# Attention on a negated adjacency, with z accumulated in place, a contiguous head operand and an OR pass on VectorE

**Trace summary.** The page is one execution under the profiler, slowest core; times in us unless marked ns, Lnnn a source line. Parts: engine busy times, 40 slices in busy tenths (PEclk is TensorE's granted clock), DMA queues, the critical chain, the costliest instruction groups (busy, mean ns, idle before and its releaser), DMA issues.

```text
span 714.6 us, 17165 instructions
## 1 busy us (share of the span) xinstructions
PE 669.9 (94%) x7127; PEld 552.0 (77%) x7127; DVE 531.8 (74%) x889; ACT 523.5 (73%) x744; POOL 220.1 (31%) x237
## 2 busy tenths in 40 slices
PE   4547999999999999999999999999999999999995
PEld 4447998998999999999999999999984444444443
DVE  2999989999998999899899899989877011111104
ACT  2799999999989989999998999999632232222232
POOL 4014523557547419408434141440511000000000
PEclk9968999999999999999999999999999999999999
DMA  8979999419609706903940110000015022444001
GB/s 177 100 154 210 106 194 145 46 49 195 70 2 230 80 4 194 108 12 122 144 47 18 44 17 1 2 10 23 2 48 218 16 69 108 147 148 142 6 16 30
DMA packets 47464, 61.70 MB, mean 86 GB/s; under 512 B 22944, under 2 KB 40992, under 8 KB 44960
## 3 DMA queue, kind: packets, MB, share of 16 engines
q0 software_dynamic: 18432, 16.79, 25.2%
q1 hardware_dynamic: 28768, 43.73, 19.9%
q10 hardware_dynamic: 192, 0.13, 0.1%
HBM read 94.11 MB, written 16.84 MB: 155 GB/s over the span
## 4 chain that ended last, share of the span: by engine, by line
PE 76%; ACT 20%; issue 1%; DVE 1%; DMA 1%; SPq 0%; DVEq 0%; ACTq 0%
PE ps L638 26%; PE ps L648 24%; ACT ring L787 17%; PE ps L683 16%; PE ps L665 5%; PE ps L673 2%; PE ps L576 1%; ACT parts L794 1%; DMA xs<-in_x_dram 1%; PE ps L554 1%; ACT parts L821 0%; PE ps L593 0%; PE ps L719 0%; PE ps L725 0%; ACT s_all L783 0%
## 5 line engine op out<-in xcount | busy, mean ns | idle before, releaser
L787 ACT ACTIVATE ring<-s_all,dbig 128x512 fp8e4<-128x512 f32 x589 | 431.2, 857 | 24.3 <-PE ps L638 24.3
L638 PE MATMUL ps<-parts,ring 128*128 128x132 f16 x4096 | 415.2, 223 | 24.8 <-DVE ring L1160 22.5
L648 PE MATMUL ps<-parts,maskT 128*128 128x260 f16 (+1 forms) x2048 | 387.2, 270 | 0.0
L638 PEld LDWEIGHTS ps<-parts,ring 128*128 128x128 fp8e4 x4096 | 323.9, 98 | 50.9 <-issue 25.7
L1178 DVE TENSOR_SCALAR ring<-s_all,dneg 128x512 uint8<-128x512 f32 x435 | 227.3, 619 | 14.3 <-PE ps L638 14.2
L648 PEld LDWEIGHTS ps<-parts,maskT 128*128 128x128 fp8e4 x2048 | 162.4, 98 | 0.0
L1160 DVE TENSOR_TENSOR ring<-ring,maskT 128x2048 int32<-128x2048 int32 x64 | 149.7, 2341 | 3.2 <-ACT ring L787 3.2
L492 POOL DMA_DIRECT2D mask<-in_adj_dram x128 | 79.7, 638 | 65.1 <-DMA mask<-in_L_gnn_x_dram 24.0
L1289 DVE TENSOR_TENSOR sums<-ps,xs 128x512 f32<-128x512 f32 x7 | 4.8, 692 | 119.5 <-PE ps L673 119.5
L683 PE MATMUL ps<-maskT,mask 128*128 128x512 fp8e4 x384 | 90.0, 387 | 0.0
L683 PEld LDWEIGHTS ps<-maskT,mask 128*128 128x128 f16 x384 | 36.8, 96 | 52.9 <-issue 8.0
(11 more groups left out here) (133 smaller groups left out, 365.4 us busy)
## 6 DMA issues: line engine op xcount, KB each, us to landing
mask<-in_adj_dram POOLq DMA_DIRECT2D x128, 128.0 KB, 13.7
mask_words<-maskT SPq DMA_DIRECT2D x6, 2048.0 KB, 7.4
maskT<-mask_words SPq DMA_DIRECT2D x4, 2048.0 KB, 8.5
s_all<-s_rows SPq DMA_DIRECT2D x7, 1024.0 KB, 9.3
ring<-mask_words SPq DMA_DIRECT2D x2, 2048.0 KB, 10.6
xs<-in_x_dram SPq DMA_DIRECT2D x8, 256.0 KB, 6.8
mask<-in_L_gnn_x_dram SPq DMA_DIRECT2D x4, 512.0 KB, 7.9
x_sums<-x_turned_sums SPq DMA_DIRECT2D x128, 16.0 KB, 3.3
```

What stands on the lines that cost most here:

```text
L638: mm = pe.matmul(ps[:, bank, at:at + HB], ringf8[:, c % RING, h, cols, k], head_parts[:, c * K + k, h], start=(c == 0 and k == 0 and (h == ...
L648: mm = pe.matmul(ps[:, 2 * t + 1, HB:HB + width], maskTf8[:, par, c, cols, k], z_x2_part[:, c * K + k, r, 0:width], start=False, stop=done ...
L787: return act.activation(ringf8[:, c % RING, h, :, k], s_all[:, par, h, :], ACT.Relu, bias=dbig[:, c * K + k, h:h + 1], scale=STEP_GAIN, sa ...
```

**Old kernel.**

| what | value |
|---|---|
| median of 3 runs | 716.37 us (716.34 to 716.73) |
| profiled execution, its own time | 716.45 us |
| its span in the trace | 714.6 us, granted clock 0.981 |
| busy: TensorE matmul, weight load | 669.9 us (94%), 552.0 us (77%) |
| busy: VectorE, ScalarE, GpSimd | 531.8 us (74%), 523.5 us (73%), 220.1 us (31%) |
| chain of waits that ended last | PE 76%, ACT 20%, DVE 1%, DMA 1% |
| L1028, transpositions of the adjacency on VectorE | 32, mean 1231 ns, idle before them 0.1 us in all |
| L1133, VectorE's copies out of PSUM, 392 columns | 32, mean 563 ns |
| L310, one of GpSimd's sums | 29, mean 846 ns |

**Reference program.**

```python
hp = (h @ W).reshape(n, H, FH)
s = jnp.einsum('nhf,hf->hn', hp, a_src)
d = jnp.einsum('nhf,hf->hn', hp, a_dst)
e = jax.nn.leaky_relu(s[:, :, None] + d[:, None, :], ALPHA)
e = jnp.where(adj[None, :, :] > 0, e, -jnp.inf)
attn = jax.nn.softmax(e, axis=2)
out = jnp.einsum('hij,jhf->ihf', attn, hp).reshape(n, H * FH)
return jax.nn.elu(out)
...
# second layer, twice (x1 = the first layer's result, x2 an input):
ax = adj @ x
h = ax + (1.0 + eps[0]) * ax
for i in range(L):
    h = jax.nn.relu(h @ W[i].T + b[i])
```

**Patch.** The adjacency bytes hold −1 in fp8 in place of 1. After a transposition, VectorE ORs the sign bit into every byte, 1024 words for a tile. The sign does not survive the AND with the comparisons' byte, and the plain adjacency times z is added, negated, onto the heads' z columns in PSUM (positive z less all z), so that the separate z columns and GpSimd's subtraction go away. The layout of parts changes: a head's 132 operand columns lie in one run, where they lay in four of 33. For each tile and block there were six matmuls (four of 132 columns, two of 260); now there are seven: four of 132, one of 198 (three heads' z columns, operand and PSUM in three runs of 66), one of 194 (the fourth head's z columns with x2's high part) and one of 128 (x2's low part). In the first four chunks of stage 0 the sixth has 66 columns and the seventh is left out. VectorE copies 260 columns out of PSUM for a tile where it copied 392.

```diff
-MASK_ONE = 1.0
+MASK_ONE = -1.0
+MASK_SIGNS = -0x7F7F7F80
...
-        parts = sb("parts", [P, NT, 2, 2 * H * G + F], F16)
+        parts = sb("parts", [P, NT, H * HB + 2 * F], F16)
...
-        group_parts = parts[:, :, :, 0:2 * H * G].rearrange("p t r (q n) -> p t r q n", q=2)
-        head_parts = parts[:, :, :, 0:2 * H * G].rearrange("p t r (q h g) -> p t h q r g", q=2, h=H)
...
+        group_parts = parts[:, :, 0:H * HB].rearrange("p t (h q r g) -> p t r q h g", h=H, q=2, r=2)
+        head_parts = parts[:, :, 0:H * HB].rearrange("p t (h n) -> p t h n", h=H)
...
-            settle(eng.tensor_tensor(full[:, t0:t1, :, 2, :], az[:, t0:t1], full[:, t0:t1, :, 2, :],
-                                     ALU.subtract))
...
-                                     full[:, t0:t1, :, 2, :], ALU.add)
+                                     full[:, t0:t1, :, 2, :], ALU.subtract)
...
-                            width = H * G if first and c < X2_FROM else H * G + F
-                            for r in range(2):
-                                mm = pe.matmul(ps[:, 2 * t + 1, HB:HB + width],
-                                               maskTf8[:, par, c, cols, k],
-                                               z_x2_part[:, c * K + k, r, 0:width],
+                            neighbours = maskTf8[:, par, c, cols, k]
+                            pe.matmul(ps[:, 2 * t, 0:BANK0].rearrange("p (h n) -> p h n", n=HB)[:, :, HZ:HB],
+                                      neighbours, head_parts[:, c * K + k, 0:3, HZ:HB],
+                                      start=False, stop=done, skip_group_check=True)
+                            width = HZ if first and c < X2_FROM else HZ + F
+                            mm = pe.matmul(ps[:, 2 * t + 1, HZ:HZ + width], neighbours,
+                                           parts[:, c * K + k, H * HB - HZ:H * HB - HZ + width],
+                                           start=False, stop=done, skip_group_check=True)
+                            if width > HZ:
+                                mm = pe.matmul(ps[:, 2 * t + 1, HB:HB + F], neighbours,
+                                               x2part[:, 1, c * K + k, :],
                                                start=False, stop=done, skip_group_check=True)
...
-                ).then_inc(turned, 1)
+                ).then_inc(turned_words, 1)
+                dve.wait_ge(turned_words, n * K + (t + 1))
+                dve.tensor_scalar(maskT[:, par, :, t * P:(t + 1) * P], maskT[:, par, :, t * P:(t + 1) * P],
+                                  MASK_SIGNS, None, ALU.bitwise_or).then_inc(turned, 1)
```

More of the change, by code:

```diff
@@ L60, in gat_gin_resnorm_kernel @@
     HB = 4 * G
-    AZ = H * HB
-    AX = AZ + H * G
+    HZ = 2 * G
+    AX = H * HB
     ACC = AX + F
@@ L114, in gat_gin_resnorm_kernel @@
         x2_turned_sums = sb("x2_turned_sums", [P, K * F], F32)
+        vz_all = sb("vz_all", [P, 2, 2, NT, H], F32)
         third_part = sb("third_part", [P, GROUP * H * G], F32)
         ps = ctx.enter_context(nc.psum_tensor("ps", [P, 8, 512], F32))
-        group_parts = parts[:, :, :, 0:2 * H * G].rearrange("p t r (q n) -> p t r q n", q=2)
-        head_parts = parts[:, :, :, 0:2 * H * G].rearrange("p t r (q h g) -> p t h q r g", q=2, h=H)
-        z_x2_part = parts[:, :, :, H * G:2 * H * G + F]
-        x2part = parts[:, :, :, 2 * H * G:2 * H * G + F].rearrange("p t r f -> p r t f")
-        flat_parts = parts[:].rearrange("p t r n -> p (t r n)").bitcast(F32)
+        group_parts = parts[:, :, 0:H * HB].rearrange("p t (h q r g) -> p t r q h g", h=H, q=2, r=2)
+        head_parts = parts[:, :, 0:H * HB].rearrange("p t (h n) -> p t h n", h=H)
+        x2part = parts[:, :, H * HB:H * HB + 2 * F].rearrange("p t (r f) -> p r t f", r=2)
+        flat_parts = parts[:].rearrange("p t n -> p (t n)").bitcast(F32)
         xT = mask[:, K:2 * K, :].rearrange("p s j -> p (s j)").bitcast(F32)
@@ L132, in gat_gin_resnorm_kernel @@
         a_all = flat_sums[:, F:F + H * 2 * FH].rearrange("p (h f) -> p h f", h=H)
-        vz = flat_sums[:, ACC * K - 2 * NT * H:ACC * K].rearrange("p (q t h) -> p q t h", q=2, h=H)
-        vz_den = flat_sums[:, ACC * K - 4 * NT * H:ACC * K - 2 * NT * H].rearrange(
-            "p (q t h) -> p q t h", q=2, h=H)
+        vz, vz_den = vz_all[:, 0], vz_all[:, 1]
         own = F + H * 2 * FH
@@ L210, in gat_gin_resnorm_kernel @@
         second_ready = sem("second_ready")
+        turned_words = sem("turned_words")
         turned = sem("turned")
@@ L300, in gat_gin_resnorm_kernel @@
         full = sums[:, :, 0:H * HB].rearrange("p t (h q g) -> p t h q g", h=H, q=4)
-        az = sums[:, :, AZ:AX].rearrange("p t (h g) -> p t h g", h=H)
         g_out = full[:, :, :, 1, 0:FH]
@@ L505, in combine @@
             def combine(n, tiles=tuple(range(K))):
-                base = n * 5
+                base = n * 4
                 made = [0]
@@ L610, in add_x2 @@
                 for q in range(2):
-                    mm = pe.matmul(ps[:, 2 * t + 1, HB + H * G:HB + H * G + F],
+                    mm = pe.matmul(ps[:, 2 * t + 1, HB:HB + F],
                                    maskTf8[:, par, c, t * P:(t + 1) * P, k], x2part[:, q, c * K + k, :],
```

**Estimate beforehand.** From about 80 to 530 us the attention stages were taken as bound by TensorE, VectorE close behind. The sum 716.4 − 4.6 + 6.2, plus half a microsecond for late stages, gave 718.5 us, range 711 to 729.

**After the run.** The kernel needs nearly the same time, 0.41% more.

The changed kernel took 719.05 us (median of 20, 716.32 to 721.54), the kernel before 716.14 us (median of 20): ratio 1.0041, 95% interval 1.0032 to 1.0050, or 2.9 us slower. The profiled execution took 721.54 us, the slowest of the 20, with a span of 718.5 us (the third longest) at a granted clock of 0.976, so its trace shows the losses larger than the median does. In the changed kernel the head matmuls are L635, the three that follow L644, L648 and L652, the OR pass L1036, VectorE's copies out of PSUM L1139.

The account below looks back on a forecast made before the run.

Parts of the forecast that it names:

- The price of the pass: New pass on VectorE: 0.5 ns an element, about 0.7 us for 1024 words, 0.8 with its wait.
- The opening: Before the first stage, where VectorE runs without a gap: the new passes add 3.2 us.
- Stages 0 and 1: From 110 to 180 us VectorE idles 1.1 us and TensorE already lacks 2.3: the pass adds 3 us.
- Late stages: VectorE's 3.2 us idle in 70 just takes the passes; half a microsecond lost where VectorE falls behind.
- TensorE's saving: Matmuls for each tile and k: 6 ns less of about 463, 0.77 us a stage, 4.6 us over stages 2 to 7.

**Why the prediction was right, and which terms were off.**

The forecast was 718.5 us, slower by about 2.1; measured were 719.05 us, slower by 2.9. The direction and the cause came out. That the time came out so closely is in part luck: five terms of the sum were off, and their errors nearly cancelled.

The main cause of the slower time is the new OR pass on VectorE. Without it the changed kernel took 714.08 us, 2.0 us faster than the kernel before; with it, 2.9 us slower. So the pass costs 4.9 us, what the clock takes behind its wait included, and everything else in the change gains 2.0. The pass added alone to the old kernel cost 7.7 us.

- *The price of the pass.* Forecast about 0.7 us for 1024 words, from 128 and 256 elements of like operations; the trace shows 704 ns. The Trainium skill, "VectorE: DVE Perf Modes", section "The perf-mode tier table (the rule you actually need)", gives a one-input pass over fp32 in SBUF twice the rate of a two-input one, and 1227 ns for 2048 elements. The trace goes the same way for int32: 704 ns for 1024 words, against 2382 ns for the two-input AND over 2048.
- *The opening, forecast +3.2 us: four passes of 0.8 each, with a wait.* The mechanism held at a smaller size, as the wait beside a pass came to next to nothing (1.1 us for all 32). TensorE waited 20.0 us for its first masked chunk, before 17.5, so 2.5 us longer; the traces of the other kernels have the same 20.0 us with these four passes and the same 17.5 without. The first head matmul moved from 45.7 to 48.5 us, 2.8. Leaving out only these four passes brought the kernel to 716.41 us, 2.6 less by ratios.
- *Stages 0 and 1, forecast +3, as VectorE had little to spare there.* The step held, and TensorE's wait at the start of stage 2 rose from 0.77 to 3.52 us. But stage 2 began 4.1 us late in all, and less the 2.8 of the opening that is 1.3 us net, for a shorter wait at stage 1 and TensorE's quicker matmuls, which the forecast counted from stage 2 on alone, give some back.
- *Late stages, forecast to take the pass in VectorE's idle time, with half a microsecond of loss.* They took it whole: VectorE rose from 66.75 to 69.62 us of 70, and 1070 matmuls passed from 250 to 320 us with the pass as without. The forecast set 3.2 us of idle time in 70 against the passes of one stage; a stage lasts 59.25 us, so that its share was 2.75. It was still enough.
- *TensorE's saving, forecast 6 ns for each tile and block, 4.6 us in stages 2 to 7.* Mis-sized: 3.6 ns (462.9 to 459.3), 0.46 us a stage, 2.8 us in six. What came out smaller is the heads: a head matmul of 132 columns fell by 1.9 ns on average (60.7 to 58.8), not 2.7. The other columns, in three matmuls for two, took 3.9 ns more (220.0 to 223.9), where the forecast had 4.5.
- *The clock, not in the forecast.* After the wait at stage 2 TensorE was granted 0.50 of full speed for about five microseconds, and that stage took 2.6 us more than a later one in the profiled execution. Filling the wait with 56 matmuls whose result nobody reads kept the clock at 1.00 and brought the median from 719.05 to 717.19 us, 1.7 less by ratios. The Trainium skill, "TensorE: Matmul & The Clock Gate", section "What's actually happening", says that the lower clock is the default and that activity releases it; the run with the filled wait agrees.

In the profiled execution, whose span is 3.9 us longer than that of the one before, the sum is 2.8 in the opening, 1.3 up to stage 2 and 2.6 for the clock, less 2.8 of TensorE's saving. So the forecast gave TensorE 1.8 us too much and left out a clock loss of about the same size (1.7 us by the medians with and without the filled wait); against these stood 0.4 too much for the opening, 1.7 for stages 0 and 1 and 0.5 for late stages.

Not settled: no run separated the heads' single operand run from the rest of TensorE's side; the 1.9 ns are read from distances between starts alone. How often the clock falls at which of the two boundaries is known only from one profile for each kernel. The granted clock of whole executions says little: in the changed kernel the three executions with 0.980 were the three fastest (716.32 to 717.39 us) and the seventeen with 0.976 to 0.979 took 718.30 or more, but neither in the kernel before nor in the one without the pass did a higher granted clock go with a shorter time.

**What to carry to other kernels.**

A pass moved onto an engine is priced where that engine has no slack, not by its mean: in the changed kernel the passes of the late stages cost nothing, and the four before the first matmul cost over half of what the pass took (2.6 of 4.9 us). Where one engine's stage can start only after another's copy, look whether the copier's queue is late at that boundary, and add to the wait what the clock takes behind it. A faster bottleneck engine also reaches its other waits sooner: in the trace without the four passes of the opening, where the first head matmul began as early as before (45.7 us), the wait at stage 1 was 2.29 us, before 1.55.

**What the runs showed of the hardware that was not expected.**

TensorE's clock fell behind some short waits and not behind others. Behind waits of 0.66, 1.14 and 1.55 us at stage 1 the granted clock stayed at 1.00 (the filled kernel, the changed one, the one before), as it did behind 1.48 us at stage 2 in the kernel without the four passes of the opening. Behind 2.29 and 2.36 us at stage 1 (without those four passes, and without any) it fell to 0.54 and 0.50, averaged from 118 to 120 us, and behind 3.52 and 4.32 us at stage 2 (the changed kernel, and the old one with the pass) to 0.50 and 0.51, averaged over the first microseconds of that stage. These are single profiles.

A head matmul of 132 columns cost 60.7 ns with its operand in four runs of 33 columns and 58.8 in a single run, averaged over the four of a unit, while the matmuls of 128 and 194 columns in one plain run took 55.0 and 82.5 ns, and that of 198 columns in three runs 86.4. The Trainium skill, "TensorE: Matmul & The Clock Gate", section "Wait — 56ns, not 53.3ns?", gives the columns at 2.4 GHz plus about 2.5 ns; the plain matmuls of 128 and 194 columns agree within a nanosecond, the split operands come out 3.2 (132 columns) and 1.4 ns (198) higher, and so do the heads in a single run, by 1.3. So laying a head's operand in one run took away 1.9 of its 3.2 ns.
